# GpSimd waits for its scatters and gathers to land, four at a time

## The edit

GpSimd gets a wait ahead of every second tile of the scatter (each tile is two scatters) and ahead of every second tile of the gather. It waits until all the scatters, or all the gathers, issued so far have landed. Nothing else is changed. There are 7 such waits in each of the two loops; the gather's wait at chunk 6 stands right behind one that was there already.

```diff
                 for i in range(HALF):
+                    if i and i % 2 == 0:
+                        pool.wait_ge(s_scat, 16 * 2 * i)
                     for r in range(2):
                         pool.indirect_dma_start(xs_dram[:, :], bass.IndirectOffsetOnAxis(slot_at[:, r, i:i + 1], 0),
                                                 x_rows[:, i * C:(i + 1) * C], None).then_inc(s_scat, 16)
...
                     for i in range(TILES_CHUNK):
                         tile = (c - DENSE) * TILES_CHUNK + i
+                        if i % 2 == 0 and tile:
+                            before_c = c if i else c - 1
+                            pool.wait_ge(s_yg[before_c % 2], 16 * 2 * (TILES_CHUNK * ((before_c - DENSE) // 2) + (i or TILES_CHUNK)))
                         for r in range(2):
                             pool.indirect_dma_start(y_rows[c % 2][:, r, i, :], None, ys_dram[:, :],
                                                     bass.IndirectOffsetOnAxis(slot_at[:, r, tile:tile + 1], 0)
```

## The computation

```python
# layer 0, first half: mixture of experts with two choices per token
s = sigmoid((concat([x_flat, t_flat]) @ W_router.T))
_, topk_idx = top_k(s + router_bias, 2)
gates_full = sum(one_hot(topk_idx, 8) * gates[..., None], axis=1)
for e in range(8):
    h = gelu(x_flat @ r_w1[e].T)
    routed_out = routed_out + h @ r_w2[e].T * gates_full[:, e:e + 1]
out = (shared_out + routed_out) / 4
# layer 0, second half: each of 8 experts picks 8 tokens of each sequence
# layers 1 to 3: an LSTM, an RNN and a leaky recurrence, each with a feed-forward block
```

## Where the time went without the edit

| what | value |
|---|---|
| median of three runs | 587.0 us |
| the profiled execution's own time | 587.87 us |
| its span | 586.0 us |
| TensorE busy | 528.7 us (90%) |
| VectorE busy | 432.5 us (74%) |
| ScalarE busy | 358.9 us (61%) |
| GpSimd busy | 190.4 us (32%) |
| chain that ended last: TensorE | 72% |
| chain that ended last: VectorE | 12% |
| chain that ended last: "another core or an unknown queue" | 8% |

### Profiler output for the unedited kernel

The page is one execution under the profiler, slowest core; times in us unless marked ns, Lnnn a source line. Parts: engine busy times, 40 slices in busy tenths (PEclk is TensorE's granted clock), DMA queues, the critical chain, the costliest instruction groups (busy, mean ns, idle before and its releaser), DMA issues.

```text
span 586.0 us, 10336 instructions
## 1 busy us (share of the span) xinstructions
PE 528.7 (90%) x3320; PEld 456.2 (78%) x3320; DVE 432.5 (74%) x1091; ACT 358.9 (61%) x815; POOL 190.4 (32%) x212
## 2 busy tenths in 40 slices
PE   8999999507999967769999998999999999999997
PEld 7877876306788957669999987778989988988785
DVE  4977678006686646549988635998999999999966
ACT  5567753104755615425745225789988888888965
POOL 5688857760005272799044000000000011000100
PEclk9999999757999987969999999999999999999998
DMA  8539831112909640220030000011111111113121
GB/s 288 182 127 363 279 112 46 49 48 76 274 23 305 212 121 15 53 71 22 2 122 10 1 1 1 1 36 20 33 23 20 19 29 29 29 28 54 29 64 37
DMA packets 40901, 47.67 MB, mean 81 GB/s; under 512 B 22848, under 2 KB 33632, under 8 KB 40288
## 3 DMA queue, kind: packets, MB, share of 16 engines
q1 hardware_dynamic: 38800, 42.67, 23.8%
q0 software_dynamic: 2048, 4.33, 2.6%
HBM read 35.70 MB, written 10.69 MB: 79 GB/s over the span
## 4 chain that ended last, share of the span: by engine, by line
PE 72%; DVE 12%; another core or an unknown queue 8%; ACT 3%; issue 3%; DMA 1%; POOL 0%; SPq 0%; DVEq 0%; ACTq 0%
PE bank L1782 8%; PE bank L375 7%; PE bank L377 7%; PE bank L376 7%; PE bank L2237 4%; PE bank L2323 4%; PE bank L2227 4%; PE bank L2264 3%; PE bank L2265 3%; PE bank L1852 2%; PE bank L449 1%; PE bank L2312 1%; PE bank L968 1%; PE bank L2350 1%
## 5 line engine op out<-in xcount | busy, mean ns | idle before, releaser
L2618 POOL CAST h_high<-h 128x256 fp32r<-128x256 f32 x15 | 6.4, 426 | 197.7 <-ACT h L2429 191.3
L375 PE MATMUL bank<-x_high,sw_high 128*128 128x512 f32 x62 | 27.1, 436 | 21.6 <-DVE hidden L817 21.6
L375 PE MATMUL bank<-xin_high,sw_high 128*128 128x256 f32 x128 | 44.1, 345 | 0.4 <-DVE sw_low L1753 0.2
L2264 PE MATMUL bank<-taps_high,q1T 128*128 128x512 f32 x94 | 43.1, 459 | 1.0 <-ACT q1T L2392 0.6
L1073 POOL DMA_INDIRECT y_rows<-routed_y,slot_at x32 | 31.8, 993 | 29.9 <-DVE ctok L1095 10.6
L2265 PE MATMUL bank<-taps_low,q1T 128*128 128x512 f32 x94 | 37.1, 394 | 0.0
L863 POOL DMA_INDIRECT routed_x<-x_rows,slot_at x32 | 31.0, 970 | 17.7 <-issue 11.2
L376 PE MATMUL bank<-xin_low,sw_high 128*128 128x256 f32 x128 | 36.0, 282 | 0.0
L377 PE MATMUL bank<-xin_high,sw_low 128*128 128x256 f32 x128 | 36.0, 281 | 0.0
L2227 PE MATMUL bank<-x,lstm_wx 128*128 128x128 f32 x256 | 34.4, 277 | 1.7 <-ACT gates_t L2365 0.9
L1985 ACT ACTIVATE pb<-bank 128x512 f32<-128x512 f32 x32 | 19.3, 604 | 26.9 <-PE bank L377 26.8
(11 more groups left out here) (333 smaller groups left out, 1786.0 us busy)
## 6 DMA issues: line engine op xcount, KB each, us to landing
big<-gates_scratch SPq DMA_DIRECT2D x3, 2048.0 KB, 7.4
onehot<-topi_scratch SPq DMA_DIRECT2D x8, 512.0 KB
w<-in_f_w SPq DMA_DIRECT2D x11, 256.0 KB
routed_y<-y_out SPq DMA_DIRECT2D x13, 204.0 KB, 3.3
xs<-routed_x SPq DMA_DIRECT2D x13, 192.0 KB, 5.8
w_ring<-routed_w SPq DMA_DIRECT2D x15, 132.0 KB, 2.5
outT<-x SPq DMA_DIRECT2D x15, 128.0 KB, 2.1
xT<-in_xT SPq DMA_DIRECT2D x3, 512.0 KB, 7.2
```

Of the source, the lines that this page charges most:

```text
L375: pe.matmul(dst, wh[:, cols], vh[:, :], start=start, stop=False)
L2264: pe.matmul(dst, q, taps_high[:, 2 - j, :], start=True, stop=False)
```

## Measured

The kernel now needs 6.1% less time.

The kernel with the waits takes 551.2 us, the median of ten runs (549.72 to 554.44), against 586.68 us for the kernel before in the same session. The ratio is 0.9386, with a 95% interval of 0.9354 to 0.9417: 36 us less. The profiled execution took 552.38 us and has a span of 551.1 us.

A forecast was written before the change was run, and what follows sets the result against it. Where the change acts, waits and no engine's work were taken to bound the kernel, the longest VectorE's 30.84 us. 587 - 24 (scatters' stall) + 4 (later sorted rows) - 4 (gathers) = 563 us, range 546 to 604 us.

The forecast's parts named there:

- That the stalls belong to the series of scatters and gathers: Scatters and gathers: VectorE's nameless waits (30.84 us; 5.73 and 7.15 us) come from GpSimd issuing indirect DMAs back to back.
- VectorE coming back a little after GpSimd had fallen silent: Profile before: VectorE resumes at 134.15 us, 3 us after GpSimd's scatters end, and at 223.67 us just behind a gather series.
- That something VectorE needs, most likely its next instructions, was held up: Scatters and gathers: VectorE stands still because something it needs, most likely its next instructions, is delayed during back-to-back indirect DMAs.
- That VectorE would get through at one of the first pauses: Scatters: VectorE resumes after four scatters and a pause, about 7 us, so some 24 of the 30.84 us go.
- That the scatters would end near 143 us and give back 4 us: Scatters: they end about 12 us later, near 143 us; the sorted rows load only after that, costing some 4 us.
- That the gathers would give 4 us: Gathers: half of the two nameless pieces' 12.9 us goes, less a little for GpSimd's longer loop, so 4 us gained.
- The way to the other side: Pauses may not free VectorE: scatters 12 us longer, about 6 us more behind gathers, 605 us; 0.35 for slower by over 1%.
- the one gap of 2.09 us: Scatters of the kernel before: GpSimd's one existing gap, taken as its own wait and as the estimate of one added pause.

## Review

### Why the prediction was right, and where it was wrong

The main cause of the 36 us: GpSimd issued its 32 scatters, and later its gathers, one every 1.27 us, and while it did so TensorE's completion signals (the semaphore updates by which other engines learn that a product is done) fell behind, up to 27.28 us for one product of the gate weights that VectorE was waiting for. The waits lower the rate to four scatters in 6.3 us at that place, and the same signal is then 0.42 us late. A signal that was 10.37 us late among the gathers is 0.01 us late. That it is the rate was shown on the scatters: with five small GpSimd operations in place of each wait the kernel took 567.38 us, with one such operation ahead of each scatter (one every 1.53 us) 568.85 us, and with waits that were already met 591.24 us, the time of the kernel before beside them being 591.48 us.

- **That the stalls belong to the series of scatters and gathers** was right: with the scatters' waits alone the kernel was 21 us faster, with the gathers' alone 18 us. It was read from VectorE coming back a little after GpSimd had fallen silent, and that sign was weaker than it looked: with waits that were already met the last scatter went out 1.6 us earlier, and the stall ended no earlier.
- **That something VectorE needs, most likely its next instructions, was held up** was wrong in the likeliest reading; this step failed. VectorE's copy of the gate weights waited for TensorE's signal, which was recorded at 134.12 us for a product that had ended at 106.84 us. Nor did the trace of DMA packets show an instruction transfer between 102 and 134 us. The forecast did not suffer, and that was luck: pauses happened to cure what was really held up too.
- **That VectorE would get through at one of the first pauses**, for 24 us, was right in kind and near in size: its copy came at 107.44 us instead of 134.15 us, 26.7 us earlier. But it did not get through at a pause: with the lower rate the signals never fell far behind.
- **That the scatters would end near 143 us and give back 4 us** was right in the first part and too low in the second. GpSimd was done at 142.9 us. The sorted rows are loaded only then, and the expert groups start 20.4 us earlier, so 6.3 us of the 26.7 us were given back. The sum 24 - 4 = 20 us met the 20.4 us measured because a gain 2.7 us too small and a cost 2.3 us too small cancelled, which is luck.
- **That the gathers would give 4 us** was too low; this is the term that was mis-sized, and most of the distance from the 563 us forecast to 551.2 us. The expert groups became 14.1 us shorter, and with the gathers' waits alone the kernel was 18 us faster. The forecast took half of two pieces of the chain that the profile puts down to an unknown queue, 12.9 us, without a reason for the half. All such pieces of the stretch sum to 16.5 us (0.82 + 2.80 + 5.73 + 7.15) and all of them went. Besides, TensorE no longer stood idle for over 6 us at a time, and its granted clock from 215 to 260 us rose from 0.78 to 0.93 of full speed in the mean; how much of the 14.1 us is the clock was not separated.
- **The way to the other side**, 605 us and so just outside the stated range of 546 to 604 us, was that the one gap of 2.09 us of the kernel before had not freed VectorE, so seven like it might not. It fell, since the pauses work by keeping the mean rate down from the start and not by being long enough: 1.53 us from scatter to scatter, with no gap of 2 us before VectorE's copy, did as well.

Why that one gap freed nothing can be estimated from the traces, though no run tests it. From the first scatter to TensorE's late signals are 45.2 us, and 45.5 us where the gap was missing: 1.41 to 1.42 us for each of the 32. From the first gather to TensorE's late signals at 223.65 us are 22.8 us, 1.43 us for each of the 16 issued by then. That is as if something worked off each indirect DMA in about 1.4 us while GpSimd issued one every 1.27 us, and TensorE's signals got through freely only when nothing was left over. By this estimate the first 28 scatters, begun at 88.93 us, were worked off at 128.4 us, and the gap had ended at 126.42 us. It also fits that 1.53 us from scatter to scatter is enough.

Two readings of the profile agree with the Trainium skill. The page "Perfetto Trace Analysis", section "DMA Instruction — SWDGE (GPSIMD)", says that the recorded end of a GpSimd DMA is when its descriptors are written and not when its data has moved. The trace agrees: the fourth scatter's record ends 0.96 us after its start, and the last update of its landing comes 2.2 us after its start, so a scatter is in flight for longer than the profile's bar. The page "DMA: Bandwidth & Descriptors", section "Why a DMA increments its semaphore by 16 and not by 1", says that each of the 16 DMA engines posts one increment for a GpSimd DMA whatever its shape. The kernel's waits count 16 for each scatter and are met, which agrees; with rows of half the size that number stayed, and so did the stall. Whether these increments are what TensorE's signals queue behind, no run here shows.

Open, therefore: what the indirect DMAs and TensorE's signals share (increments, descriptor writes or something else), and why VectorE's and ScalarE's signals are spared. The scatters' own data packets do not queue: in the kernel before they start 1.5 us after the issue for the fourth scatter as for the 31st, and the last one ends at 132.10 us. A rate between one DMA every 1.27 us and one every 1.53 us was not tried, nor were pauses between the gathers that don't wait for a landing.

### What to carry to other kernels

When the chain of waits has long pieces that nothing in the program released, look at what GpSimd is doing: if it issues indirect DMAs without a break there, and the piece ends soon after the series, try slowing the series down instead of speeding it up. Here 0.26 us more per scatter won 23 us (591.48 to 568.85 us). Compare the recorded end of the producer with the recorded update of its semaphore before naming the engine that was held up.

### What the runs showed that I had not expected

TensorE's completion signals can be 27.28 us late, while no recorded one of VectorE's or ScalarE's from 85 to 262 us is over 0.01 us late, with the DMA engines busy only 19% of the time from 90 to 145 us. The step from harmful to harmless is narrow: one indirect DMA every 1.27 us for 32 in a row leaves VectorE idle for 28 to 31 us, one every 1.53 us does not. Halving the bytes of each changes nothing (ratio 0.9987).
